# Row scatters at most three in flight on three semaphores, and dense expert 5 of the fourth stream moved ahead of the gathered tiles

## The edit

Two things. The twelve scatters use three semaphores in turn in place of one for each group of four, and scatter j waits, from the fourth on, until scatter j - 3 has landed; the first load of `xs` waits for all three semaphores. And in `ORDER` the steps of dense expert 5 of stream 3, with the steps `gate_bias:5` and `add_bias:5`, move from behind the tiles to between `tile_turn:0` and `tile_turn:2` and just ahead of them. Nothing else in the list changes its place.

```diff
+SPREADS = 3
...
 gates_turn:3 add_bias:2 expert_down:4.3 gate_bias:3 add_bias:3
+expert_up:5.3
 tile_turn:0 tile_turn:1
+expert_down:5.3
 add_bias:4 gate_bias:4
+gate_bias:5 add_bias:5
 tile_turn:2 tile_up:0 tile_turn:3 tile_turn:4 tile_up:1 tile_hid:0 tile_turn:5 tile_up:2 tile_up:3
...
 give:3 tile_down:16 give:4 tile_hid:18 give:5
-gate_bias:5
 give:6 give:7 tile_down:17 tile_down:18
-add_bias:5 expert_up:5.3
 gate_bias:6 add_bias:6 add_bias:7 give:8
-expert_down:5.3
 gate_bias:7 give:9 give:10 expert_up:6.3 give:11 give:12 give:13 give:14 give:15 give:16
 give:17 expert_up:7.3 give:18 mix:0 mix:1 expert_down:6.3 mix:2 expert_down:7.3
...
-        spread_in = [sem(f"spread_in{s}") for s in range(NG)]
+        spread_in = [sem(f"spread_in{k}") for k in range(SPREADS)]
...
                         pool.wait_ge(normed_done, NORM_N[(11, s)])
-                        if s > 0:
-
-                            pool.wait_ge(spread_in[s - 1], 4 * 16)
                         for u in (2 * s, 2 * s + 1):
                             for k in range(2):
                                 j = 2 * u + k
+                                if j >= SPREADS:
+
+                                    pool.wait_ge(spread_in[j % SPREADS], 16 * (j // SPREADS))
                                 nc.gpsimd.indirect_dma_start(
                                     xs[:, :], IndirectOffsetOnAxis(ap=slot_i[:, j:j + 1], axis=0),
-                                    rows_out[:, u, :], None).then_inc(spread_in[s], 16)
+                                    rows_out[:, u, :], None).then_inc(spread_in[j % SPREADS], 16)
...
                             sp.wait_ge(ctx_normed, NS)
-                            for s in range(NG):
-                                sp.wait_ge(spread_in[s], 4 * 16)
+                            for k in range(SPREADS):
+                                sp.wait_ge(spread_in[k], 16 * (4 * NG // SPREADS))
```

More of the change, by code:

```diff
@@ L107 @@
 ORDER = """
[L108 to L156, removed]
+warm:22 input_turn:0 rows:0 rows:1 zero_rows:0 first_q:0.0 q:0.0 k:0.0 lengths:0.0 zero_rows:3 first_q:0.1 zero_rows:1
@@ new lines @@
+zero_rows:2 max:0.0 max:0.1 shift:0.0 input_turn:1 q:0.1 scores:0.0 k:0.1 lengths:0.1 rows:2 input_turn:2 exp:0.0
+shift:0.1 first_q:0.2 key_masks max:0.2 max:0.3 v:0.0 shift:0.2 shift:0.3 warm:15 q:0.2 k:0.2 scores:0.1 input_turn:3
+exp:0.1 turn:0.0 turn:0.1 exp:0.2 lengths:0.2 recip:0.0 scale:0.0 pv:0.0 recip:0.1 scale:0.1 pv:0.1 v:0.2 add:0.1
+add:0.0 stats:0.0 ctx_stats:0 max:0.4 max:0.5 shift:0.4 first_q:0.3 back_turn:0.0 rstd:0.0 norm:0.0 shift:0.5 exp:0.3
+back_turn:0.1 k:0.3 res:0.0 scores:0.2 rstd:0.1 q:0.3 turn:0.2 v:0.1 turn:0.3 pv:0.2 lengths:0.3 recip:0.2 exp:0.4
@@ new lines @@
+ctx_mask:0 recip:0.3 scale:0.2 scale:0.3 add:0.3 add:0.2 back_turn:0.2 stats:0.1 ctx_mask:1 max:0.6 max:0.7 shift:0.6
+first_q:1.0 pv:0.3 norm_turn:0.0 shift:0.7 back_turn:0.3 scores:0.3 norm:0.1 exp:0.5 turn:0.4 rows:3 res:0.1 q:1.0
+turn:0.5 ctx_turn:1.0 pv:0.4 exp:0.6 recip:0.4 pv:0.5 back_turn:0.4 v:1.0 back_turn:0.5 k:1.0 scale:0.4 ctx_mask:2
+add:0.4 recip:0.5 v:0.3 scale:0.5 lengths:1.0 add:0.5 stats:0.2 turn:0.6 norm_turn:0.1 ctx_mask:3 max:1.0 max:1.1
+shift:1.0 scores:1.0 exp:0.7 q:1.1 turn:0.7 recip:0.6 shift:1.1 ctx_turn:1.1 recip:0.7 pv:0.6 rstd:0.2 scale:0.6
@@ new lines @@
+pv:0.7 back_turn:0.6 exp:1.0 k:1.1 add:0.6 back_turn:0.7 turn:1.0 scale:0.7 first_q:1.1 lengths:1.1 pv:1.0
+back_turn:1.0 add:0.7 stats:0.3 norm:0.2 recip:1.0 scale:1.0 res:0.2 rstd:0.3 exp:1.1 norm:0.3 ctx_mask:4 ctx_mask:5
+res:0.3 scores:1.1 v:1.1 turn:1.1 max:1.2 max:1.3 shift:1.2 norm_turn:0.3 norm_turn:0.2 exp:1.2 pv:1.1 q:1.2 add:1.0
+ctx_turn:1.2 turn:1.2 shift:1.3 first_q:1.2 ctx_mask:6 k:1.2 recip:1.1 back_turn:1.1 weights:1 rstd:1.0 scale:1.1
+lengths:1.2 pv:1.2 ctx_turn:3.0 back_turn:1.2 scores:1.2 recip:1.2 exp:1.3 turn:1.3 ctx_turn:1.3 add:1.1 stats:1.0
@@ new lines @@
+scale:1.2 v:1.2 ctx_mask:7 max:1.4 pv:1.3 norm:1.0 k:1.3 exp:1.4 back_turn:1.3 q:1.3 add:1.2 norm_turn:1.0 turn:1.4
+max:1.5 ffn_up:0.0 shift:1.4 recip:1.3 scale:1.3 add:1.3 stats:1.1 first_q:1.3 shift:1.5 lengths:1.3 pv:1.4
+ffn_down:0.0 ffn_down:0.1 back_turn:1.4 recip:1.4 stats:2.0 scores:1.3 exp:1.5 scale:1.4 max:1.6 max:1.7 shift:1.6
+shift:1.7 recip:1.5 turn:1.5 norm_turn:1.1 pv:1.5 ctx_turn:3.1 norm_turn:2.0 ffn_up:0.1 scale:1.5 exp:1.6
+back_turn:1.5 add:1.5 qk:2.0 ffn_down:0.2 ffn_down:0.3 rstd:1.1 scores:2.0 weights:2 turn:1.6 exp:1.7 stats:2.1 v:1.3
@@ new lines @@
+add:1.4 stats:1.2 max:2.0 max:2.1 exp:2.0 shift:2.0 v:2.0 norm_turn:1.2 turn:1.7 shift:2.1 ffn_up:0.2 ffn_down:0.4
+ffn_down:0.5 norm_turn:2.1 pv:1.6 stats:2.2 pv:1.7 recip:1.6 ctx_turn:3.3 exp:2.1 scale:1.6 add:1.6 back_turn:1.6
+qk:2.1 recip:1.7 scale:1.7 add:1.7 stats:1.3 sums:2.0 res:1.0 max:2.2 max:2.3 recip:2.0 back_turn:1.7 scores:2.1
+shift:2.2 turn:2.0 scale:2.0 turn:2.1 sums:2.1 norm_turn:1.3 pv:2.0 ctx_turn:3.2 norm_turn:2.2 ffn_up:0.3 recip:2.1
+scale:2.1 out_turn:2.0 pv:2.1 ffn_down:0.6 exp:2.2 v:2.1 shift:2.3 qk:2.2 ffn_down:0.7 scores:2.2 exp:2.3 turn:2.2
@@ new lines @@
+exp:2.4 residual:2.0 norm_turn:2.3 pv:2.2 out_turn:2.1 turn:2.3 stats:2.3 sums:2.2 max:2.4 turn:2.4 recip:2.2
+shift:2.4 pv:2.3 add:2.0 max:2.5 scale:2.2 sums:2.3 recip:2.3 scale:2.3 sums:2.4 v:2.2 residual:2.1 out_turn:2.2
+add:2.1 shift:2.5 stats:3.0 qk:2.3 exp:2.5 rows:4 scores:2.3 turn:2.5 norm_turn:3.0 sums:2.5 recip:2.4 max:2.6 max:2.7
+residual:2.2 shift:2.6 add:2.2 norm:1.1 qk:3.0 out_turn:2.3 pv:2.4 shift:2.7 pv:2.5 weights:3 exp:2.6 residual:2.3
+scale:2.4 sums:2.6 scores:3.0 places add:2.3 exp:2.7 turn:2.6 stats:3.1 out_turn:2.4 recip:2.5 scale:2.5 sums:2.7
@@ new lines @@
+max:3.0 rstd:2.0 max:3.1 v:2.3 turn:2.7 pv:2.6 exp:3.0 norm_turn:3.1 recip:2.6 shift:3.0 residual:2.4 scale:2.6
+norm:2.0 shift:3.1 add:2.4 qk:3.1 out_turn:2.5 pv:2.7 residual:2.5 scores:3.1 turn:3.0 recip:2.7 scale:2.7 add:2.5
+res:1.1 sums:3.0 ctx_stats:1 stats:3.2 max:3.2 recip:3.0 v:3.0 out_turn:2.6 rows:5 exp:3.1 max:3.3 exp:3.2 pv:3.0
+shift:3.2 norm_turn:3.2 residual:2.6 turn:3.1 rows:6 scale:3.0 rows:7 add:2.6 turn:3.2 qk:3.2 res:2.0 out_turn:2.7
+pv:3.1 residual:2.7 scores:3.2 exp:3.3 sums:3.1 turn:3.3 shift:3.3 sums:3.2 add:2.7 recip:3.1 recip:3.2 stats:3.3
@@ new lines @@
+scale:3.1 max:3.4 v:3.1 out_turn:3.0 max:3.5 pv:3.2 exp:3.4 norm_turn:3.3 residual:3.0 out_turn:3.1 turn:3.4 shift:3.4
+residual:3.1 scale:3.2 add:3.0 pv:3.3 sums:3.3 recip:3.3 shift:3.5 add:3.1 exp:3.5 stats:4.0 scale:3.3 qk:3.3
+ctx_norm:0 norm_turn:4.0 max:3.6 rstd:2.1 rstd:1.2 scores:3.3 v:3.2 out_turn:3.2 turn:3.5 residual:3.2 out_turn:3.3
+sums:3.4 pv:3.4 exp:3.6 residual:3.3 ffn_up:1.0 ctx_norm:1 out_turn:3.4 pv:3.5 residual:3.4 recip:3.4 norm:1.2
+out_turn:3.5 rows:8 norm:2.1 res:1.2 add:3.2 sums:3.5 turn:3.6 recip:3.5 residual:3.5 exp:3.7 res:2.1 shift:3.6
@@ new lines @@
+scale:3.4 add:3.3 ctx_stats:2 max:3.7 stats:4.1 rstd:1.3 scale:3.5 add:3.4 sums:3.6 shift:3.7 norm:1.3 rstd:2.2
+add:3.5 stats:4.2 ctx_stats:3 norm:2.2 v:3.3 ffn_down:1.0 pv:3.6 recip:3.6 scale:3.6 ffn_down:1.1 turn:3.7
+out_turn:3.6 res:1.3 rstd:2.3 pv:3.7 residual:3.6 norm:2.3 sums:3.7 out_turn:3.7 norm_turn:4.2 norm_turn:4.1 stats:5.0
+rstd:3.0 residual:3.7 ffn_up:1.1 norm:3.0 recip:3.7 scale:3.7 add:3.6 add:3.7 stats:4.3 rstd:3.1 stats:6.0
+ffn_down:1.2 res:2.3 res:2.2 ffn_down:1.3 norm:3.1 stats:5.1 rstd:3.2 res:3.1 norm:3.2 ffn_up:1.2 ffn_down:1.4
@@ L157 @@
+rstd:3.3 res:3.0 norm:3.3 rstd:4.0 warm:5 ctx_rstd:0 ffn_down:1.5 norm:4.0 res:3.2 ctx_rstd:1 norm_turn:6.0 rstd:4.1
+norm:4.1 ctx_rstd:2 res:3.3 rstd:4.2 res:4.0 norm:4.2 res:4.2 res:4.1 ctx_norm:2 rstd:5.0 norm:5.0 res:5.0 rstd:4.3
 norm_turn:4.3 rstd:6.0 norm:4.3 rstd:5.1 norm:6.0 norm:5.1 res:5.1 k:4.0 q:4.0 rstd:6.1 v:4.0 ffn_up:1.3 scores:4.0
 norm:6.1 rstd:5.2 stats:6.1 stats:5.2 res:4.3 max:4.0 norm_turn:6.1 max:4.1 shift:4.0 exp:4.0 norm:5.2 k:4.1
-ffn_down:1.7 q:4.1 res:5.2 rstd:5.3 shift:4.1 rstd:6.2 norm:5.3 v:4.1 norm:6.2 exp:4.1 turn:4.0 ffn_down:1.6
@@ L160 @@
[L160 to L169, removed]
@@ L170 @@
-out_turn:4.7 residual:4.6 recip:4.7 weights:4 scale:4.7 pv:5.0 exp:5.1 exp:5.2 residual:4.7 turn:5.1 stats:7.2
-norm_turn:7.2 rstd:7.2 max:5.2 shift:5.2 turn:5.2 add:4.7 add:4.6 res:6.3 norm:7.2 stats:7.3 pv:5.1 ctx_rstd:3
-rstd:7.3 max:5.3 weights:5 ctx_norm:3 exp:5.3 norm:7.3 res:7.2 shift:5.3 q:5.2 k:5.3 back_turn:5.0 recip:5.0 v:5.1
-scale:5.0 v:5.2 back_turn:5.1 res:7.1 recip:5.1 scores:5.2 out_turn:5.0 norm_turn:7.3 pv:5.2 residual:5.0 scale:5.1
-out_turn:5.1 turn:5.3 exp:5.4 residual:5.1 rstd:8.0 max:5.4 add:5.0 shift:5.4 rows:10 back_turn:5.2 ctx_turn:7.0
@@ L175 @@
-recip:5.2 add:5.1 scale:5.2 stats:8.0 q:5.3 turn:5.4 out_turn:5.2 pv:5.3 ctx_turn:7.1 pv:5.4 rows:11 max:5.5
-residual:5.2 shift:5.5 res:7.3 back_turn:5.3 back_turn:5.4 recip:5.3 norm:8.0 scores:5.3 rstd:8.1 scale:5.3 add:5.2
-exp:5.5 norm_turn:8.0 recip:5.4 norm:8.1 res:8.1 scale:5.4 max:5.6 res:8.0 rstd:8.2 rstd:9.0 norm:9.0 norm:8.2
```

(63 more changed lines are left out.)

38 lines of the change are left out of this document (34 added, 4 removed).

## What the kernel has to compute

```python
h = _ln(x, ln_g, ln_b)
logits = h @ rw.T + rb
vals, idx = jax.lax.top_k(logits, K)                 # K = 2 of E = 8 experts
gates = jax.nn.softmax(vals, axis=-1)
hf = h.reshape(N, D)                                 # D = 128
h1 = gelu(einsum('nd,efd->enf', hf, fc1_w) + fc1_b)  # DFF = 512
eo = einsum('enf,edf->end', h1, fc2_w) + fc2_b
gathered = eo[idx_f, arange(N)[:, None], :]
mixed = (gathered * gates_f[..., None]).sum(axis=1).reshape(x.shape)
return x + mixed
```

## The kernel as it stood

| | |
|---|---|
| time, median of 3 runs | 586.46 us (585.92 to 594.3) |
| the profiled execution's own time | 589.14 us |
| its span, slowest core (core 0) | 587.3 us |
| spans of the eight cores | 579.3 to 587.3 us |
| TensorE (PE) busy | 536.1 us, 91% |
| VectorE (DVE) busy | 435.3 us, 74% |
| ScalarE (ACT) busy | 336.5 us, 57% |
| GpSimd (POOL) busy | 245.9 us, 42% |
| chain of waits, GpSimd at the scatters (L1759) | 2% of the span |
| chain of waits, scatters landing (xs<-rows_out,slot_i) | 2% of the span |
| spans of time in which `xs` scatters are issued | 492.9 to 513.1 us |
| `xs` loads, first and last issue | 515.7 to 555.9 us |

### One profiled run, no edit

The page is one execution under the profiler, slowest core; times in us unless marked ns, Lnnn a source line. Parts: engine busy times, 40 slices in busy tenths (PEclk is TensorE's granted clock), DMA queues, the critical chain, the costliest instruction groups (busy, mean ns, idle before and its releaser), DMA issues. The chain is left out here.

```text
span 587.3 us, 18827 instructions; the slowest of 8 cores (579.3 to 587.3 us)
## 1 busy us (share of the span) xinstructions
PE 536.1 (91%) x7449; PEld 413.5 (70%) x7456; DVE 435.3 (74%) x1081; ACT 336.5 (57%) x703; POOL 245.9 (42%) x354
## 2 busy tenths in 40 slices
...
GB/s 151 141 128 146 11 29 92 2 3 2 2 2 64 2 2 2 3 2 2 2 2 8 138 74 42 100 25 3 2 3 2 3 3 20 34 38 56 51 28 100
DMA packets 12230, 22.33 MB, mean 38 GB/s; under 512 B 2616, under 2 KB 9152, under 8 KB 11440
## 3 DMA queue, kind: packets, MB, share of 16 engines
...
## 5 line engine op out<-in xcount | busy, mean ns | idle before, releaser
L1697 POOL TENSOR_SCALAR rstd<-stat 128x2 f32<-128x2 f32 x52 | 11.8, 228 | 218.9 <-DVE stat L1274 218.2
L1144 ACT ACTIVATE pT<-work 128x512 f32<-128x512 f32 x128 | 69.1, 597 | 54.0 <-PE work L864 53.3
L1409 DVE TENSOR_REDUCE top<-sc 128x16 f32<-128x1024 f32 x64 | 76.4, 1217 | 8.8 <-PE sc L842 5.7
L1422 DVE TENSOR_TENSOR probs<-sc,top 128x1024 f32<-128x1024 f32 x64 | 77.4, 1215 | 3.4 <-PE work L864 2.9
L1135 ACT ACTIVATE probs<-probs 128x1024 f32<-128x1024 f32 x64 | 66.9, 1055 | 13.0 <-DVE probs L1422 12.6
L864 PE MATMUL work<-const,probs 128*128 128x128 f32 x512 | 68.7, 279 | 4.6 <-ACT probs L1135 4.2
L1721 POOL TENSOR_SCALAR rows_out<-raw,stat,rstd 128x128 f32<-128x128 f32 x88 | 70.2, 807 | 2.4
L864 PEld LDWEIGHTS work<-const,probs 128*128 128x128 f32 x512 | 56.9, 142 | 11.9 <-ACT probs L1135 6.5
L757 PE MATMUL work<-hT,w_sb 128*128 128x256 f32 x192 | 48.2, 383 | 0.0
L1325 DVE TENSOR_SCALAR keys<-work,col 128x256 f32<-128x256 f32 x64 | 30.7, 483 | 22.9 <-PE work L757 22.8
L931 PE MATMUL work<-w_sb,attT 128*128 128x128 f32 x320 | 46.0, 283 | 0.8 <-DVE att L1455 0.3
...
...
## 6 DMA issues: line engine op xcount, KB each, us to landing
...
```

Of the source, the lines that this page charges most:

```text
L1144: nc.scalar.activation(pT[:, u % 2, 4 * half:4 * half + 4, :], bank, ACT.Copy)\
L1409: nc.vector.tensor_reduce(top[:, u % 2, :].rearrange("p (g j) -> p g j", g=RG), shift_operands(u)[0], X_AXIS, ALU.max).then_inc(max_done, 1)
L1422: nc.vector.tensor_tensor(probs4, S4, top4, ALU.subtract).then_inc(scores_read, 1)
```

## A guess before measuring

Waits through the scatters bound 493 to 516 us, then TensorE paces the tiles and dense experts end the kernel. Gains of 2.7 us at the tiles' start and 2.5 in the tail sum to 5.2, hence 581.3 us, range 578.0 to 585.0.

## Timing with the edit

New time over old: 1.0136, so slower.

The changed kernel takes 594.14 us (median of 4 runs) against 586.19 us before; the ratio is 1.0136 with a 95% interval of 1.0108 to 1.0165. The prediction was 581.3 us.

The account below looks back on a forecast made before the run.

Parts of the forecast that it names:

- Twelve scatters take about 17 us in place of 22.7: GpSimd's scatters, three in flight: about 11 x 1.3 + 2.5 = 17 us, so the first tile could start near 512, not 517.6.
- the 4.54 us put down to the stop: Scatters of the kernel before: the stop in front of the third group was said to cost 4.54 us.
- While they run, the dense experts go on as before: Unwritten assumption for TensorE during the scatters: dense expert 4 still finishes at about 513.2 us; no cost given.
- Dense expert 5 fills an idle 4.39 us ahead of the first tile: TensorE from 513.2 us: its two products, 4.0 us together, fill the idle time; tile_up:0 starts perhaps 1.7 us earlier.
- The clock of 0.68 behind the idle time comes back: TensorE's clock in 520 to 525 us: without the idle time ahead of it, some 1.0 us more comes back.
- The tail gives 2.5 of the 4 us: Kernel end: TensorE sheds 4 us, but VectorE's mixes and sums end near 581.9 instead of 584.34, giving 2.5 us.
- The strongest way to no gain: Scatters landing 4.5 us after issue whenever others are in flight: pace 1.75 us, end near 516, time stays 586 us.

## Looking back

### Why the prediction was wrong

It said 581.3 us, faster by 5.2; the kernel took 594.14 us, slower by 1.36% (1.08 to 1.65%). The main cause: the kernel before stopped GpSimd after every four scatters until they had landed, and the change lets twelve go out without a stop. While such a run lasts, the other engines of the cores of one die, 4 to 7, wait for semaphore events long after the work behind these is done. On core 5 VectorE waited 8.5 us between two dense sums of 0.35 us each, though their products had long been there, and the first `tile_up`, the first tile's product with its expert's weights, came at 526.7 us, against 514.6 us on core 1 of the same execution. With the two stops taken out and nothing else changed the kernel took 590 to 592 us beside 585.3 us, a ratio of 1.008, with the same waits on the same four cores; with the three semaphores but without the moved dense expert it took 591.5 and 592.7 us in two runs beside 586.2; with the dense expert moved alone 587.7. So it is the missing stops that cost; by what way the scatters delay the other engines was inferred from waits and is open.

Point by point:

- *Twelve scatters take about 17 us in place of 22.7, paced by their issue.* Right in the time. From the first scatter to the first load of `xs` it was 16.4 us on cores 1 and 5, 17.5 us on the slowest to get there, and a scatter went out every 1.23 to 1.26 us. (The 22.7 us were core 0's; the other cores had needed 20.5 to 22.7. And the 4.54 us put down to the stop are the time that one scatter took to land: the stop left GpSimd idle for 4.33 us, 0.3 us of which stand ahead of every scatter.)
- *While they run, the dense experts go on as before.* This step was never written down: a cost put at nothing without a reason, and it is the one that failed. The prediction reckoned the scatters as a load on GpSimd and the DMA queues alone and let TensorE arrive at the end of dense expert 4 at an unchanged time. On cores 4 to 7 it arrived some 10 us later: dense expert 4 ended at 520.4 us on core 5 and at 508.2 us on core 1.
- *Dense expert 5 fills an idle 4.39 us ahead of the first tile, and the tiles start 1.7 us earlier.* This failed too. That wait was read on core 0, the slowest of its profile. On the other seven cores it was 0 (cores 1 and 3), 1.4, 1.6, 2.2, 4.4 and 4.5 us. And in the list only the first of the expert's two products stands ahead of the first tile; the second, 2.0 us at full clock, stands between the tile's `tile_turn` and its `tile_up` and pushes that back on every core. With the dense expert moved alone the first `tile_up` came 1.3 to 5.1 us later behind the first scatter, 2.8 us in the mean of the eight cores; on core 0 it was 6.9 us from `tile_turn` to `tile_up` in place of 2.8. The other half of the change takes away what idle time was left, since the tiles are there earlier.
- *The clock of 0.68 behind the idle time comes back, worth 1.0 us.* In part. On core 0 the clock went from 0.68 to 1.00 in 520 to 525 us, on core 2 from 0.78 to 1.00 in 515 to 520 us; on cores 1 and 3 it had been 1.00 there before. It bought nothing that shows: the first `tile_up` of these four cores came 26.2 to 27.7 us behind the first scatter, 25.7 to 27.4 us before. On cores 4 to 7 a longer idle time made it worse: 0.66 over 10 us behind the late events on core 5. With the dense expert moved alone some idle time was left, and core 0's clock was 0.50 in 515 to 520 us.
- *The tail gives 2.5 of the 4 us.* Right in mechanism and near in size: with the dense expert moved alone, the time from the first `tile_up` to the end fell by 0.8 to 3.7 us, 2.2 us in the mean (core 1: 66.1 to 62.7 us). What bounds the tail then is indeed the way over `ys`: the first mix of core 1 waits 5.42 us for its load, 0.52 before.
- *The strongest way to no gain: scatters that land 4.5 us after issue.* Not what happened; GpSimd stood idle for 0.3 us ahead of each, as ever. The harm fell on engines that have nothing to do with the scatters.

On the four unharmed cores the time from first scatter to end fell by 1.1 to 3.0 us (core 1: 91.8 us before, 88.8 after) where 5.2 was said. There the scatter half alone would have done better than both: with it alone that time fell by 3.4 to 6.5 us (core 1: 86.4 us). So even without the late events the forecast would have been too high, by the dense expert's start.
